# Preparation of a two-layer graph network: squares, sums, scaling and the low digit's difference on GpSimd, the low digit's one-hot on ScalarE

## The diff under test

GpSimd squares the coordinates, adds the three squares in two instructions, and later scales the coordinates. It also subtracts the ten places from the low digit, into the low half of `hot`. ScalarE squares that difference in place and takes relu(1 - square), which is the one-hot of the low digit. VectorE keeps the high digit's one-hot and the rest. New semaphores order the steps; a scratch tile `t3p` takes the place of the part of `shp` that VectorE had used.

```diff
+            def unit_vectors(q, u, turn):                     # GpSimd
+                b = pieces[u]
+                pool.wait_ge(pc_in[u], 96 * turn + 96)
+                wait_past(pool, vec_done, q)
+                pool.tensor_tensor(shp, b.vec, b.vec, ALU.mult).then_inc(vec_step, 1)
+                pool.wait_ge(vec_step, 2 * q + 1)
+                xyz = shp.rearrange("p (e c) -> p e c", c=SH)
+                pool.tensor_tensor(rootp, xyz[:, :, 0], xyz[:, :, 1], ALU.add).then_inc(vec_step, 1)
+                pool.wait_ge(vec_step, 2 * q + 2)
+                pool.tensor_tensor(rootp, rootp, xyz[:, :, 2], ALU.add).then_inc(pc_sq, 1)
+                pool.wait_ge(digits_set, q + 1)
+                wait_past(pool, hot_used, q)
+                pool.tensor_tensor(hot[:, 1], b.hl[:, 1, :].unsqueeze(2).broadcast_to([P, W8, LO]),
+                                   bins98[:, 0:LO].unsqueeze(1).broadcast_to([P, W8, LO]), ALU.subtract).then_inc(low_diff, 1)
+                pool.wait_ge(vec_scale, q + 1)
+                wait_past(pool, pc_out[u], 96 * turn)
+                pool.tensor_tensor(b.side.rearrange("p (g t) -> p g t", t=SIDE)[:, :, 0:24].rearrange("p g (t c) -> p g t c", c=SH),
+                                   b.vec.rearrange("p (g t c) -> p g t c", t=TPG, c=SH),
+                                   rootp.rearrange("p (g t) -> p g t", t=TPG).unsqueeze(3).broadcast_to([P, PG, TPG, SH]),
+                                   ALU.mult).then_inc(vec_done, 1)
...
             def count_bins(q, end=False):                     # TensorE
                 pe.wait_ge(hot_built, q + 1)
+                pe.wait_ge(low_built, q + 1)
...
             with act.Fori(0, PIECES) as q:                    # ScalarE
                 act.wait_ge(pc_sq, q + 1)
                 act.activation(rootp, rootp, ACT.Sqrt).then_inc(pc_root, 1)
+                act.wait_ge(low_diff, q + 1)
+                act.activation(hot[:, 1], hot[:, 1], ACT.Square).then_inc(low_squared, 1)
+                act.wait_ge(low_squared, q + 1)
+                act.activation(hot[:, 1], hot[:, 1], ACT.Relu, scale=-1.0, bias=ones[:, 0:1]).then_inc(low_built, 1)
                 for j in range(ZEACH):
                     z_copies(q * ZEACH + (ZFIRST + j))
                     z_leave(q * ZEACH + (ZFIRST + j))
...
-                pl(tt(shp, b.vec, b.vec, ALU.mult))           # VectorE
-                red(rootp, shp.rearrange("p (e c) -> p e c", c=SH), AX, ALU.add).then_inc(pc_sq, 1)
...
+                wait_past(dve, low_diff, q - 1)
                 pl(ts(hi, t1p, MAGIC, -MAGIC, ALU.add, ALU.add))
                 pl(stt(out=g3(lo10, TPG), in0=g3(hi, TPG), scalar=-float(LO), in1=bin_, op0=ALU.mult, op1=ALU.add))
+                dve.sem_inc(digits_set, 1)
                 wait_past(dve, hot_used, q)
-                for h in range(2):
-                    last = tt(hot[:, h], ...is_equal)
-                last.then_inc(hot_built, 1)
+                tt(hot[:, 0], ...is_equal).then_inc(hot_built, 1)
...
-                dve.tensor_tensor(vmax[:, 0:1], vmax[:, 0:1], t1p[:, PG:PG + 1], ALU.max).then_inc(qsem, 1)
-                dve.reciprocal(rootp, rootp).then_inc(qsem, 1)
-                dve.wait_ge(qsem, 2 * q + 2)
-                tt(sv[:, :, 0:24]..., b.vec..., g3(rootp, TPG)..., ALU.mult).then_inc(pc_done, 1)
+                dve.tensor_tensor(vmax[:, 0:1], vmax[:, 0:1], t1p[:, PG:PG + 1], ALU.max).then_inc(pc_done, 1)
+                dve.reciprocal(rootp, rootp).then_inc(vec_scale, 1)
```

More of the change, by code:

```diff
@@ L152, in build @@
             at += n
-        assert max(at, NFIX + LO * W8) <= TW, at
+        assert max(at, NFIX + (LO + 1) * W8) <= TW, at
         fixed_sb, cnt8, tot, need, incl, begin, run0, older, gbin, zrow, spread = views
@@ L232, in build @@
         pc_sq, pc_root = sem("pc_sq"), sem("pc_root")
-        psem, qsem = sem("pc_step"), sem("pc_tail")
+        psem = sem("pc_step")
+        digits_set, vec_step, vec_done = sem("digits_set"), sem("vec_step"), sem("vec_done")
+        vec_scale, low_diff, low_squared, low_built = sem("vec_scale"), sem("low_diff"), sem("low_squared"), sem("low_built")
         bound_in, bound_red, bound_out = sem("bound_in"), sem("bound_red"), sem("bound_out")
@@ L260, in build @@
         shp, rootp, t1p, t2p = v[:4]
+        t3p = T_all[:, NFIX + LO * W8:NFIX + (LO + 1) * W8]
         class Piece:
@@ L452, in load @@
                 wait_past(sp, pc_done, q - 1)
+                wait_past(sp, vec_done, q - 1)
                 sp.dma_start(b.src, src_cols[:, bass.ds(q * W8, W8)]).then_inc(pc_in[u], 16)
@@ L462, in store @@
                 sp.wait_ge(pc_done, q + 1)
+                sp.wait_ge(vec_done, q + 1)
                 sp.dma_start(side[:, bass.ds(q * 5 * W8, 5 * W8)], b.side).then_inc(pc_out[u], 16)
@@ L636, in _ @@
             pool.wait_ge(zeroed, 16 * n)
+            def unit_vectors(q, u, turn):
[18 more added lines that the diff above has]
+                                   ALU.mult).then_inc(vec_done, 1)
+            for u in range(2):
+                unit_vectors(u, u, 0)
+            with pool.Fori(1, PIECES // 2) as h:
+                for u in range(2):
+                    unit_vectors(h * 2 + u, u, h)
             pool.wait_ge(bound_in, 1)
@@ L1408, in _ @@
             dve.memset(vmax[:, :], 2.0).then_inc(psem, 1)
-            STEPS = 31
+            STEPS = 30
             g3 = lambda v_, c_: v_.rearrange("p (g t) -> p g t", t=c_)
@@ L1439, in make_piece @@
                 pl(stt(out=t2p, in0=t1p, scalar=-float(K), in1=b.src, op0=ALU.mult, op1=ALU.add))
-                pl(ts(shp[:, 0:W8], t2p, 0.25, -0.375, ALU.mult, ALU.add))
+                pl(ts(t3p, t2p, 0.25, -0.375, ALU.mult, ALU.add))
                 bin_ = sv[:, :, 24:32]
-                pl(ts(bin_, g3(shp[:, 0:W8], TPG), MAGIC, -MAGIC, ALU.add, ALU.add))
+                pl(ts(bin_, g3(t3p, TPG), MAGIC, -MAGIC, ALU.add, ALU.add))
                 pl(stt(out=g3(t2p, TPG), in0=bin_, scalar=-4.0, in1=g3(t2p, TPG), op0=ALU.mult, op1=ALU.add))
@@ L1445, in make_piece @@
                 pl(ts(g3(t1p, TPG), bin_, 1.0 / LO, -(0.5 - 0.5 / LO), ALU.mult, ALU.add))
+                wait_past(dve, low_diff, q - 1)
                 pl(ts(hi, t1p, MAGIC, -MAGIC, ALU.add, ALU.add))
                 pl(stt(out=g3(lo10, TPG), in0=g3(hi, TPG), scalar=-float(LO), in1=bin_, op0=ALU.mult, op1=ALU.add))
+                dve.sem_inc(digits_set, 1)
                 wait_past(dve, hot_used, q)
-                for h in range(2):
-                    last = tt(hot[:, h], b.hl[:, h, :].unsqueeze(2).broadcast_to([P, W8, LO]),
-                              bins98[:, 0:LO].unsqueeze(1).broadcast_to([P, W8, LO]), ALU.is_equal)
-                last.then_inc(hot_built, 1)
+                tt(hot[:, 0], b.hl[:, 0, :].unsqueeze(2).broadcast_to([P, W8, LO]),
+                   bins98[:, 0:LO].unsqueeze(1).broadcast_to([P, W8, LO]), ALU.is_equal).then_inc(hot_built, 1)
                 pl(dve.tensor_copy(s0[:, :, 0:TPG], g3(b.dst, TPG)))
@@ L1475, in make_piece @@
                 assert step[0] == STEPS, step
-                dve.tensor_tensor(vmax[:, 0:1], vmax[:, 0:1], t1p[:, PG:PG + 1], ALU.max).then_inc(qsem, 1)
-                dve.reciprocal(rootp, rootp).then_inc(qsem, 1)
-                dve.wait_ge(qsem, 2 * q + 2)
-                tt(sv[:, :, 0:24].rearrange("p g (t c) -> p g t c", c=SH),
-                   b.vec.rearrange("p (g t c) -> p g t c", t=TPG, c=SH),
-                   g3(rootp, TPG).unsqueeze(3).broadcast_to([P, PG, TPG, SH]), ALU.mult).then_inc(pc_done, 1)
+                dve.tensor_tensor(vmax[:, 0:1], vmax[:, 0:1], t1p[:, PG:PG + 1], ALU.max).then_inc(pc_done, 1)
+                dve.reciprocal(rootp, rootp).then_inc(vec_scale, 1)
             make_piece(0, 0, 0)
```

## The program it belongs to

```python
N, E = 50000, 850000                      # edges sorted by dst
h = relu(layernorm(x))
msg = einsum('eoi,eib->eob', W[edge_types - 1], h.reshape(6250, 8, 16)[src])      # layer 0
x = x + (segment_sum(msg, dst) + segment_sum(Bv[edge_types - 1], dst))
h = relu(layernorm(x))
rhat = edge_vec / (norm(edge_vec, axis=-1) + 1e-12)       # edge_vec: (E, 3)
sh1 = rhat * sqrt(3.0)
# layer 1, two rounds: per-edge weights from edge_attr (E, 48), messages from node dst and sh1,
# mean over the edges of each src, batch norm
x = x + layer1(h, edge_attr, sh1, src, dst)
```

## Where the time went without the edit

| what | number |
|---|---|
| time, median of 3 (range) | 22261.89 us (22244.63 to 22274.79) |
| profiled execution, its span | 22245.78 us, 22244.1 us |
| VectorE in the preparation, 300 to 500 us | 191.82 of 200 us busy |
| TensorE in the same 200 us | 139.03 us busy, granted clock 0.52 |
| ScalarE and GpSimd in the same 200 us | 29.72 and 0.00 us busy |
| the two one-hots of a piece (L1450) | 32 x 4487 ns |
| square, sum, scaling (L1429, L1430, L1479) | 16 x 1458, 16 x 1453, 16 x 1458 ns |
| reciprocal (L1477), root (L1140) | 16 x 2746, 16 x 550 ns |
| last scaling of a piece begins | 599.14 us |

### Profiler output for the unedited kernel

One profiled execution on the slowest core, in us unless ns is written; L12 is line 12 of the kernel. 1 busy time (PEld: TensorE's weight loads), 2 busy tenths in 40 slices (PEclk: granted clock), 3 DMA queues, 4 the chain that ended last, 5 costly groups with the idle time before them and its releaser, 6 DMA issues. The chain is left out here.

```text
span 22244.1 us, 478895 instructions
## 1 busy us (share of the span) xinstructions
PE 15459.7 (70%) x137837; PEld 9312.9 (42%) x137837; DVE 18788.3 (84%) x35560; ACT 11479.1 (52%) x23410; POOL 15939.1 (72%) x18227
## 2 busy tenths in 40 slices
PE   5333777777777777776666647777777777777776
PEld 2222333333333333333656544444444444444443
DVE  8215888888888888888999998888888888888888
ACT  1001444444444444444999965555555555555554
POOL 0675777777777777777777757777777777777776
PEclk6556888888888888887777768888888888888888
DMA  4333333333333333332444432222222222222222
GB/s 147 80 80 108 111 111 111 106 111 111 111 106 111 111 108 109 111 111 96 118 118 118 118 88 46 47 46 47 46 47 46 47 46 47 47 46 47 46 47 43
DMA packets 1355298, 1864.36 MB, mean 84 GB/s; under 512 B 497379, under 2 KB 1137507, under 8 KB 1298789
## 3 DMA queue, kind: packets, MB, share of 16 engines
q1 hardware_dynamic: 835620, 1342.87, 19.3%
q0 software_dynamic: 483776, 469.85, 10.1%
q10 hardware_dynamic: 35842, 50.96, 0.6%
HBM read 1452.58 MB, written 409.77 MB: 84 GB/s over the span
## 5 line engine op out<-in xcount | busy, mean ns | idle before, releaser
L619 POOL DMA_INDIRECT arena<-s_tab,arena x7072 | 6704.9, 948 | 2301.1 <-issue 2077.7
L728 POOL DMA_INDIRECT rows_d<-arena x6656 | 6394.3, 961 | 2204.0 <-issue 2077.5
L975 PE MATMUL wide<-w,arena 64*128 64x320 f32 x13312 | 2988.3, 538 | 2211.3 <-DVE arena L1632 1643.0
L1050 PE MATMUL wide<-w,arena 64*128 64x320 f32 x14144 | 2866.4, 498 | 1958.7 <-DVE arena L1753 1938.4
L1753 DVE TENSOR_TENSOR arena<-wide,arena 128x640 f32<-128x640 f32 x3536 | 2890.8, 818 | 338.7 <-PE wide L1050 173.5
L1641 DVE TENSOR_REDUCE arena<-arena 128x40 f32<-128x640 f32 x3328 | 2690.2, 808 | 390.0 <-DMA rows_d<-arena 389.3
L1632 DVE TENSOR_TENSOR arena<-wide,arena 128x640 f32<-128x640 f32 x3328 | 2649.4, 816 | 244.6 <-PE wide L975 177.1
L1762 DVE TENSOR_REDUCE arena<-arena 128x32 f32<-128x640 f32 x3536 | 2853.0, 807 | 0.0
L1325 ACT ACTIVATE arena<-duo,b 128x512 f32<-128x512 f32 x884 | 607.4, 687 | 3992.1 <-PE duo L1042 3958.7
L975 PEld LDWEIGHTS wide<-w,arena 64*128 64x128 f32 x13312 | 1195.8, 210 | 3111.2 <-issue 1779.8
L1230 ACT ACTIVATE arena<-arena,ones 128x8 f32<-128x8 f32 x832 | 257.7, 310 | 4176.7 <-DMA rows_d<-arena 4176.7
(11 more groups left out here) (206 smaller groups left out, 25440.5 us busy)
## 6 DMA issues: line engine op xcount, KB each, us to landing
arena<-rows_d SPq DMA_DIRECT2D x3536, 172.0 KB, 2.3
arena<-in_attr SPq DMA_DIRECT2D x208, 1024.0 KB
arena<-rel SPq DMA_DIRECT2D x208, 1024.0 KB
arena<-in_attr_rows SPq DMA_DIRECT2D x208, 768.0 KB
arena<-s_tab,arena POOLq DMA_INDIRECT x7072
rows_d<-arena POOLq DMA_INDIRECT x6656
rows_d<-zero ACTq DMA_DIRECT2D x198, 172.0 KB
side<-arena SPq DMA_DIRECT2D x16, 1040.0 KB
```

Of the source, the lines that this page charges most:

```text
L619: pool.indirect_dma_start(out=dst_, out_offset=None, in_=tab, in_offset=bass.IndirectOffsetOnAxis(ap=idx, axis=0)).then_inc(signal, 16)
L728: pool.indirect_dma_start(out=rows_d[t // 4], out_offset=bass.IndirectOffsetOnAxis(ap=ui[:, s % GPT, t:t + 1], axis=0), in_=M[:, s % GPT, ...
L975: last = pe.matmul(wide[k % 2][:, j, 0:WN], hT[half, s % 2, k * P:(k + 1) * P], w2_sb[0][half, :], start=True, stop=True)
L1050: last = pe.matmul(wide[k % 2][:, j, 0:WN], bhT[half, s % 2, k * P:(k + 1) * P], w2_sb[1][half, :], start=True, stop=True)
```

## On the chip

Run time went up by 0.97%.

| | before | after |
|---|---|---|
| time, median (range) | 22262.17 us (22244.63 to 22274.79, 4 runs) | 22475.79 us (22472.54 to 22483.6, 4 runs) |
| ratio, 95% interval | | 1.0097 (1.008 to 1.0115) |
| profiled execution, its span | 22245.78 us, 22244.1 us | 22475.19 us, 22473.5 us |
| first gather of layer 0 begins | 623.38 us | 838.31 us |
| a period of the preparation | 31.3 us | 45.5 us |

What follows compares the result with a forecast made beforehand. Bound: the low buffer's loop, 5.7 + 8.0 + 23.1 + 3.7 = 40.5 us, about 41 with hand-overs. Fifteen periods add 145 us, the first piece 15, roughly 23 mostly return: net about 137, so 22,400 us (22,335 to 22,490, 8 in 10).

Steps and rivals of the forecast that it cites:

- a ring: Preparation: subtraction, square and relu, tiles and count run in series through one low buffer, 40.5 us, about 41 with hand-overs.
- the subtraction's 5.7 us: GpSimd's 4160-element subtraction for the low digit, sized at 1.30 ns per element from two GpSimd rows.
- VectorE's work fits beside it: Preparation: VectorE's work, some 22.5 us a piece, and GpSimd's other work, about 6 us, fit beside the 41 us loop.
- The period: One piece of the preparation: about 41 us with hand-overs, 9.7 us more than before.
- the fifteen periods: Fifteen longer periods of the preparation add 145 us.
- the first piece: Start of the preparation: the first piece adds some 15 us.
- GpSimd could run slower beside VectorE: Preparation: a possible slowdown of GpSimd that adds time; no size or separate chance given.
- ScalarE's two passes: Square and relu of the low digit on ScalarE: 4160 elements, about 4.0 us each, 8.0 us together.
- the tiles at 23.1: ScalarE's three table tiles: from the first tile's copy to TensorE's count, 23.1 us a piece.
- The end of the preparation: Roughly 23 us from the last scaling's end to the first gather mostly go, as index stores leave earlier.
- The strongest rival: TensorE gets its full clock, tiles shorten about 3 us each, loop about 31 us, time near 22,240 us; doubted, no separate chance.
- VectorE alone: Preparation: about 8.9 us a piece leaves VectorE, so that engine alone could go at some 22.5 us.

## Looking back

### Why the prediction was right, and where a term was wrong

**Direction and cause: right.** The forecast was that a ring would bind which had not bound before: GpSimd subtracts into the one buffer of the low digit's one-hot only after TensorE's count of the piece before, ScalarE squares and takes the relu, makes its three tiles after that, and TensorE counts after the tiles. The trace shows this ring without a gap, at 45.5 us a piece against 31.3 us before, when VectorE set the pace. This is the main cause of the 213.6 us: with ScalarE's tiles put ahead of its square and relu, and nothing else changed, the kernel took 22307.82 us, only 60.5 us above the kernel before in the same comparison, so some 153 us came from the order alone. With the low digit's part of the change alone the loss was 214.6 us, the same as with all of it.

**The size: one term was mis-sized most.** The forecast was 22,400 us and the time 22,475.79 us, 76 us more, near the upper end of the range of 22,335 to 22,490. The step that failed is the subtraction's 5.7 us, drawn from the slope between two small GpSimd instructions, together with the statement that VectorE's work fits beside it: it fits by its length, as VectorE sat idle for 10.4 us a period, but not by its place. The subtraction took 7.35 us by itself and 11.6 us in the ring. The other 4.2 us are a wait: the end of TensorE's count releases both engines at once, VectorE's one-hot of the high digit begins 0.1 us ahead, and GpSimd stands still until it has ended. With VectorE's one-hot made to wait for the subtraction, the subtraction took 7.35 us in every piece, the period fell to 41.0 us and the time to 22395.14 us, 65.7 us closer to the kernel before. The period was forecast at 41 us and came at 45.5, and the fifteen periods added 211 us where 145 were forecast: 66 of the 76 us are that. A smaller miss is the first piece, put at some 15 us: its tiles began 23.2 us later than before (124.89 against 101.66 us), as ScalarE reached them only after VectorE had made the digits, GpSimd the subtraction (from 110.14 us) and ScalarE itself square and relu. The forecast did say that GpSimd could run slower beside VectorE, but gave it no price, though the two were bound to start on the same signal.

**Terms that held.** ScalarE's two passes were put at 8.0 us and took 7.4; the tiles at 23.1 and took 22.7; the count stayed at 3.7. That the 41 us of the forecast agrees with the 41.0 of the run without the collision is partly luck: the subtraction was put 1.7 us too low and the rest about 1 us too high, with half a microsecond for the hand-overs. The end of the preparation gave back nearly what was forecast, 20 of 23 us: 24.4 us had lain between the last count and the first gather, and now it is 4.7 us. From count to count the fifteen periods grew by 211.3 us; with 23.2 us for the first piece, less 19.6 us given back, that makes the 214.9 us by which the first gather came later.

**The way to the other side.** The strongest rival in the forecast was that TensorE would be granted its full clock in the longer gaps, and its tiles shorten. It was not: from 300 to 500 us the granted clock was 0.51, against 0.52 before, and the three tiles took 22.7 us against 23.1 before.

**The gain that was not there even without the ring.** The forecast had VectorE alone going from 31.3 us a piece to some 22.5, as 8.9 us of work left it. With ScalarE's tiles put first VectorE set the pace again, but at 35.3 us: its one-hot took 11.68 us, 7.2 of them held by GpSimd's subtraction, and GpSimd's four instructions on the coordinates held it for another 5.5 us. 22.5 + 7.2 + 5.5 = 35.2. With the coordinates alone on GpSimd the period was 32.4 us, against 31.3, and the time 22262.05 us, 14.8 us above the kernel before.

### What to carry to other kernels

Before work is moved from a full engine to idle ones, write down the ring that its buffer closes: here one buffer, refilled only after its last reader, put subtraction, square, relu, tiles and count into one line, and the order of two blocks on ScalarE was worth 153 us. A second buffer for the low digit, another way to open the ring, was not run. Where a release starts VectorE and GpSimd on large operands in the same moment, count the two as one engine, as for the one-hot and the subtraction here, and let the one on the critical path go first: that was worth 65.7 us here. Work moved from VectorE to GpSimd is worth only what VectorE is not held up by it.

### What the runs showed of the hardware

In these pieces the holding of VectorE and GpSimd by each other is all or nothing, and goes by who begins first: with GpSimd 0.02 us ahead its subtraction took 7.35 us and VectorE's one-hot 11.68; with VectorE 0.11 us ahead the one-hot took 4.49 us and the subtraction 11.59. The Trainium skill, page "SBUF — State Buffer", section "Who interferes with whom", says that the two share a pair of ports under an exclusive lock for the length of an instruction, and that the order of issue decides who is blocked. The traces agree, for VectorE's two-input instructions and also for one-input casts (0.36 us alone, 7.52 us held) and tensor_scalars (0.38 us alone, 2.5 us held).

A held instruction is counted as busy. VectorE's busy time over the whole span rose from 18788.3 to 18849.3 us, although 16 x 8.9 = 142 us of work had left it. A cast that took 0.36 us where it was not held shows a mean of 7074 ns.

GpSimd's rate was lower than the slope of its small instructions: 7.35 us for 4160 elements with two operands is 1.77 ns an element, where the step from 116 to 232 elements (474 to 625 ns) had given 1.30. Without the 0.32 us that these two rows leave as a fixed part it is 1.69. The Trainium skill, page "GPSIMD Engine Reference", section 3.1, has 4497 ns for a tensor_tensor of 2048 fp32 elements; scaled to 4160 elements that is an estimate of 9.1 us, above the 7.35 us that the runs measured. The measurement decides here.
